# A windowed-attention stack: query norms in the exponential's scale, work moved between engines, a new order

### Which function is being tuned?

```python
def shift_token(t):                       # second half of the channels from the token before
    t1, t2 = jnp.split(t, 2, axis=-1)
    t2 = jnp.pad(t2, ((0, 0), (1, 0), (0, 0)))[:, :-1]
    return jnp.concatenate([t1, t2], axis=-1)

def l2norm(t):
    return t / jnp.clip(jnp.linalg.norm(t, axis=-1, keepdims=True), 1e-12)

def _layer(x, wqkv, qs, ksc, wo, lg, lb, w1, b1, w2, b2):      # DEPTH = 2 of these
    h = shift_token(x)
    q, k, v = jnp.split(h @ wqkv, 3, axis=-1)                   # 8 heads of 64 each
    ...
    q = l2norm(q) * qs
    k = l2norm(k) * ksc
    q, k = rotary_xpos(q, k)          # q * cos * scale + rotate_half(q) * sin * scale; k with 1 / scale
    o = local_attention(q, k, v)      # windows of 64 tokens, each with the window before; softmax(8 * q k^T)
    x = x + o @ wo
    h = shift_token(x)
    mu = h.mean(-1, keepdims=True)
    var = h.var(-1, keepdims=True)
    h = (h - mu) / jnp.sqrt(var + 1e-05) * lg + lb
    a, g = jnp.split(h @ w1 + b1, 2, axis=-1)
    return x + (a * jax.nn.gelu(g, approximate=False)) @ w2 + b2

x = x + global_attention(layernorm(layernorm(x)))   # 16 heads of 64, ALiBi bias, the first stage
x = x + layers(layernorm(x))                        # the second stage
```

### What was edited?

The queries are no longer scaled by their inverse norms before the transposition. The mask is added to the unscaled scores, VectorE keeps the plain maximum of each row beside the row's inverse norm and a constant -1 in `rn`, a new small reduction per half unit (`fold`) multiplies the three into `shift`, and the exponential takes the inverse norm as its scale and `shift` as its bias. GpSimd's scaling of the queries goes; the scaling of the keys (`scale_keys`) and the layer norm's scaling (`normalise`) go from VectorE to GpSimd; the copy of the transposed keys (`take_keys`) goes from VectorE to ScalarE. `root_step` keeps one value per norm where it wrote four copies, and `rn` has four buffers instead of two. The order of calls is new on all engines.

```diff
@@ -588,16 +588,16 @@
         return dve.tensor_scalar(work[:, :, 0].bitcast(I32), work[:, :, 1].bitcast(I32), -0.5, RSQRT_GUESS,
                                  ALU.mult, ALU.add)
     if i == 2:
-        return dve.tensor_reduce(work[:, :, 3], work[:, :, 0:2], AX.X, ALU.mult)
+        return dve.tensor_reduce(work[:, :, 4], work[:, :, 0:2], AX.X, ALU.mult)
     if i == 3:
-        return dve.reciprocal(work[:, :, 3], work[:, :, 3])
+        return dve.reciprocal(work[:, :, 4], work[:, :, 4])
     if i == 4:
-        return dve.tensor_reduce(work[:, :, 2], work[:, :, 0:4:3], AX.X, ALU.add)
+        return dve.tensor_reduce(work[:, :, 2], work[:, :, 0:5:4], AX.X, ALU.add)
     if i == 5:
-        return dve.tensor_reduce(work[:, :, 7], work[:, :, 1:3], AX.X, ALU.mult)
+        return dve.tensor_reduce(work[:, :, 5], work[:, :, 1:4], AX.X, ALU.mult)
     if i == 6:
-        return dve.reciprocal(work[:, :, 3:7], work[:, :, 7:8].broadcast_to([P, work.shape[1], 4]))
-    return dve.tensor_reduce(rn, work[:, :, 2:7], AX.X, ALU.add)
+        return dve.reciprocal(work[:, :, 5], work[:, :, 5])
+    return dve.tensor_reduce(rn, work[:, :, 2:6:3], AX.X, ALU.add)
 class StackNorm(NamedTuple):
@@ -655,11 +655,11 @@
...
-    root = sb("root", [P, 2 * FH + NB, 8])
-    rn = sb("rn", [P, 2, 2 * FH + NB])
+    root = sb("root", [P, 2 * FH + NB, 6])
+    rn = sb("rn", [P, 4, 2 * FH + NB, 3])
...
     biased = sb("biased", [P, 2, 2, FPAIR, P])
-    negmax = sb("negmax", [P, 2, 2, FPAIR])
+    shift = sb("shift", [P, 2, 2, FPAIR])
...
@@ -739,7 +740,7 @@
...
-    PAIRS = range(-1, 20)
+    PAIRS = range(-2, 13)
     with nc.Block() as block:
@@ -773,11 +774,11 @@
                 sp.dma_start(out_dram[:, j::NT, :], X[:, j::NT, :]).then_inc(stored, 16)
             for K in PAIRS:
-                move_values(2 * K + 1)
-                move_values(2 * K + 2)
-                shift_tokens(2 * K - 1)
+                move_values(2 * K + 3)
+                move_values(2 * K + 4)
                 shift_tokens(2 * K)
-                store(K - 12)
+                store(K - 3)
+                shift_tokens(2 * K + 1)
             sp.wait_ge(stored, 16 * NT)
         @block.gpsimd
@@ -825,14 +826,27 @@
             def rotate_keys(n):
                 rotate(n, k_raw, k_cos, k_sin, k_cosined, k_sined, k_rotated)
-            def scale_queries(n):
-                if not 0 <= n < U:
-                    return
-                pool.wait_ge(q_rotated, n + 1)
+            def scale_keys(n):
+                if not 0 <= n < U:
+                    return
+                pool.wait_ge(k_rotated, n + 1)
                 pool.wait_ge(rn_stepped, root_steps(n + 1))
-                v = heads(q_raw[:, n % 2])
-                nc.gpsimd.tensor_tensor(v, v, rn[:, n % 2, 0:FH].rearrange("p (h o) -> p h o", o=1)
-                                        .broadcast_to([P, FH, DH]), ALU.mult).then_inc(q_scaled, 1)
+                v = heads(k_raw[:, n % 2])
+                nc.gpsimd.tensor_tensor(v, v, rn[:, n % 4, FH:2 * FH, 0:1].broadcast_to([P, FH, DH]), ALU.mult)\
+                    .then_inc(k_scaled, 1)
+
+            def normalise(m):
+                if not 0 <= m < M:
+                    return
+                t, r = NB * m % TILES, m % 2
+                n = NB * (m + 2) + 1
+                pool.wait_ge(rn_stepped, root_steps(n + 1))
+                if m >= 2:
+                    pool.wait_ge(xs_turned, m - 1)
+                for i in range(NB):
+                    ins = nc.gpsimd.tensor_scalar(xs[:, r, i, :], XH[:, t + i, :], mv[:, r, i, 0:1],
+                                                  rn[:, n % 4, 2 * FH + i, 0:1], ALU.subtract, ALU.mult)
+                ins.then_inc(xs_ready, 1)
             def scale_probs(n, h):
                 if not 0 <= n < U:
@@ -850,21 +864,22 @@
                 nc.gpsimd.tensor_tensor(X[:, j::NT, :], X[:, j::NT, :], H[:, t:t + NB, :], ALU.add).then_inc(summed, 1)
             for K in PAIRS:
-                scale_probs(2 * K - 1, 1)
-                rotate_queries(2 * K + 1)
-                rotate_keys(2 * K + 1)
-                scale_probs(2 * K, 0)
-                cosine_keys(2 * K + 2)
-                scale_queries(2 * K + 1)
-                scale_probs(2 * K, 1)
-                cosine_queries(2 * K + 2)
-                rotate_queries(2 * K + 2)
-                add_input(K - 2)
-                rotate_keys(2 * K + 2)
-                scale_queries(2 * K + 2)
-                cosine_queries(2 * K + 3)
-                scale_probs(2 * K + 1, 0)
-                cosine_keys(2 * K + 3)
+                add_input(K - 4)
+                cosine_queries(2 * K - 1)
+                scale_probs(2 * K - 3, 0)
+                scale_probs(2 * K - 3, 1)
+                rotate_keys(2 * K - 1)
+                rotate_queries(2 * K - 1)
+                normalise(K - 3)
+                scale_keys(2 * K - 1)
+                cosine_keys(2 * K)
+                cosine_queries(2 * K)
+                scale_probs(2 * K - 2, 0)
+                rotate_queries(2 * K)
+                rotate_keys(2 * K)
+                scale_probs(2 * K - 2, 1)
+                scale_keys(2 * K)
+                cosine_keys(2 * K + 1)
         @block.tensor
         def _(pe):
@@ -940,7 +955,7 @@
             def turn_queries(n):
                 if not 0 <= n < U:
                     return
-                pe.wait_ge(q_scaled, n + 1)
+                pe.wait_ge(q_rotated, n + 1)
                 if n % 2:
                     if n < 15:
@@ -1088,33 +1103,33 @@
                 ins.then_inc(down_done, 1)
             for K in PAIRS:
-                mix(2 * K - 4)
+                project_values(2 * K - 2)
+                turn_normed(K - 4)
+                turn_tokens(2 * K - 1)
+                turn_keys(2 * K - 3)
+                turn_queries(2 * K - 3)
+                project_out(2 * K - 5)
+                turn_probs(2 * K - 4, 0)
+                scores(2 * K - 3)
+                hidden(K - 4, 0)
+                project_queries(2 * K - 1)
+                project_keys(2 * K - 1)
+                hidden(K - 4, 1)
+                hidden(K - 4, 2)
+                turn_probs(2 * K - 4, 1)
                 turn_queries(2 * K - 2)
                 down(K - 4)
                 turn_keys(2 * K - 2)
+                mix(2 * K - 4)
+                project_values(2 * K - 1)
+                turn_tokens(2 * K)
                 turn_probs(2 * K - 3, 0)
-                turn_tokens(2 * K)
-                project_values(2 * K - 1)
                 scores(2 * K - 2)
+                project_queries(2 * K)
+                project_keys(2 * K)
                 turn_probs(2 * K - 3, 1)
                 project_out(2 * K - 4)
-                project_queries(2 * K)
-                project_keys(2 * K)
                 mix(2 * K - 3)
-                turn_normed(K - 3)
-                turn_probs(2 * K - 2, 0)
-                turn_tokens(2 * K + 1)
-                project_out(2 * K - 3)
-                project_values(2 * K)
-                hidden(K - 3, 0)
-                turn_keys(2 * K - 1)
-                turn_queries(2 * K - 1)
-                hidden(K - 3, 1)
-                turn_probs(2 * K - 2, 1)
-                project_queries(2 * K + 1)
-                hidden(K - 3, 2)
-                scores(2 * K - 1)
-                project_keys(2 * K + 1)
         @block.scalar
         def _(act):
@@ -1135,6 +1150,15 @@
                 nc.scalar.activation(qT[:, n % 2], q_ps[:].rearrange("p (c t) -> p c t", c=FPAIR), ACT.Copy)\
                     .then_inc(qT_ready, 1)
+            def take_keys(n):
+                if not 0 <= n < U:
+                    return
+                l, j, s = unit(n)
+                act.wait_ge(k_turned, n + 1)
+                both = kT[:, s].rearrange("p c a u k -> p c (a u k)").rearrange("p c (a k) -> p c a k", a=2)
+                nc.scalar.activation(both[:, :, :, j * W:(j + 1) * W],
+                                     k_ps[:].rearrange("p (c a k) -> p c a k", c=FPAIR, a=2), ACT.Copy)\
+                    .then_inc(kT_ready, 1)
             def copy_queries(n):
                 if not 0 <= n < U:
@@ -1182,10 +1206,10 @@
             def exponential(n, h):
                 if not 0 <= n < U:
                     return
+                act.wait_ge(folded, 2 * n + h + 1)
                 for p in range(FPAIR):
-                    act.wait_ge(biased_done, 2 * FPAIR * n + FPAIR * h + p + 1)
                     nc.scalar.activation(prob[:, n % 2, h, p, :], biased[:, n % 2, h, p, :], ACT.Exp,
-                                         bias=negmax[:, n % 2, h, p:p + 1], scale=-1.0,
+                                         bias=shift[:, n % 2, h, p:p + 1], scale=rn[:, n % 4, 2 * p + h, 0:1],
                                          accum_out=sums[:, n % 2, h, p:p + 1]).then_inc(exp_done, 1)
             def take_mixed(n):
@@ -1219,30 +1243,32 @@
```

(196 more changed lines are left out.)

### What did one profiled run look like?

The page is one execution under the profiler, slowest core; times in us unless marked ns, Lnnn a source line. Parts: engine busy times, 40 slices in busy tenths (PEclk is TensorE's granted clock), DMA queues, the critical chain, the costliest instruction groups (busy, mean ns, idle before and its releaser), DMA issues. The chain is left out here.

```text
span 476.8 us, 9477 instructions; the slowest of 8 cores (472.3 to 476.8 us)
## 1 busy us (share of the span) xinstructions
PE 421.4 (88%) x3032; PEld 261.9 (55%) x3032; DVE 338.4 (71%) x1193; ACT 314.8 (66%) x825; POOL 143.5 (30%) x133
## 2 busy tenths in 40 slices
PE   0999999999999999999998477869898999898766
PEld 0335445445445465545465255648676777777654
DVE  4267555666665655677752978888999999998741
ACT  1687667667767565757741356857988889897631
POOL 0000004000000000000000558777778787787300
PEclk9999999999999999999999568897999999999987
DMA  7102322112111011101100021020101202020010
GB/s 214 50 3 76 76 59 49 39 27 53 34 27 44 14 35 44 46 14 33 45 24 22 1 45 24 7 51 13 34 20 29 52 7 56 3 45 19 7 34 22
DMA packets 22017, 17.87 MB, mean 37 GB/s; under 512 B 11300, under 2 KB 16336, under 8 KB 21968
## 3 DMA queue, kind: packets, MB, share of 16 engines
q1 hardware_dynamic: 21968, 17.26, 14.2%
HBM read 11.94 MB, written 0.59 MB: 26 GB/s over the span
## 5 line engine op out<-in xcount | busy, mean ns | idle before, releaser
L409 ACT ACTIVATE prob<-biased,negmax 128x512 f32<-128x512 f32 x128 | 91.3, 714 | 46.2 <-DVE negmax L478 45.9
L478 DVE CUSTOM_DVE_ANT_0 biased<-sc_ps,dist 128x512 f32<-128x512 f32 x128 | 81.1, 687 | 36.3 <-PE sc_ps L238 36.3
L249 PEld LDWEIGHTS pt_ps<-ident,prob 128*128 128x128 f32 x512 | 57.0, 141 | 43.3 <-issue 22.3
L488 DVE COPY PT<-pt_ps 128x512 f32<-128x512 f32 x64 | 44.2, 691 | 49.8 <-PE pt_ps L249 49.8
L249 PE MATMUL pt_ps<-ident,prob 128*128 128x128 f32 x512 | 68.7, 277 | 1.3 <-ACT PT L417 1.3
L238 PE MATMUL sc_ps<-kT,qT 64*128 64x512 f32 x256 | 64.7, 617 | 0.0
L266 PE MATMUL o_ps<-PT,V 128*64 128x512 f32 x256 | 62.2, 605 | 0.0
L1187 ACT ACTIVATE w_prob<-w_biased,w_negmax 128x128 f32<-128x128 f32 x128 | 49.9, 397 | 16.1 <-DVE w_negmax L1297 16.1
L786 POOL MEMSET w_kT<- 128x512 f32 x1 | 0.5, 524 | 185.3 <-POOLq L170 185.3
L417 ACT ACTIVATE PT<-pt_ps 128x512 f32<-128x512 f32 x64 | 38.0, 594 | 22.2 <-PE pt_ps L249 22.1
L841 POOL TENSOR_TENSOR w_prob<-w_prob,w_rinv 128x512 f32<-128x512 f32 x32 | 36.3, 1133 | 41.4 <-DVE w_rinv L1306 41.4
(11 more groups left out here) (156 smaller groups left out, 875.6 us busy)
## 6 DMA issues: line engine op xcount, KB each, us to landing
Rs<-r_rows SPq DMA_DIRECT2D x32, 128.0 KB, 3.0
w_V_even<-w_V SPq DMA_DIRECT2D x28, 128.0 KB, 2.3
thirds<-in_L_ffn_wqkv_dram SPq DMA_DIRECT2D x6, 256.0 KB, 3.4
r_rows<-rinvT SPq DMA_DIRECT2D x64, 1.0 KB
l_rope<-in_c_rope_dram SPq DMA_DIRECT2D x2, 512.0 KB, 5.3
l_w<-in_L_ffn_w_dram SPq DMA_DIRECT2D x2, 341.0 KB
X<-in_x_dram SPq DMA_DIRECT2D x2, 256.0 KB, 3.8
wqkv<-in_L_attn_Wq_dram SPq DMA_DIRECT2D x1, 512.0 KB, 5.2
```

Source lines behind the costliest of these rows:

```text
L249: ins = nc.tensor.transpose(pt_ps[:, h, q * P:(q + 1) * P], prob[:, g % 2, NT * h + q, k * P:(k + 1) * P], ident[:])
L409: nc.scalar.activation(prob[:, g % 2, i, :], biased[:, n % BIASED, :], ACT.Exp, bias=negmax[:, n:n + 1], scale=-1.0, accum_out=sums[:, g, ...
L478: nc.vector.tensor_tensor_reduce(out=biased[:, n % BIASED, :], in0=sc_ps[:, n % SC_BANKS, :], in1=dist[:, c:c + S], scale=slope(head), sca ...
L488: nc.vector.tensor_copy(PT[:, 1, n % PTN, :], pt_ps[:, 1, :]).then_inc(pt_copied[1], 1)
```

### How fast was the old version?

| what | value |
|---|---|
| time, median of 3 | 478.95 us (478.3 to 480.66) |
| profiled execution, its own time | 478.58 us |
| span of its slowest core | 476.8 us (all cores 472.3 to 476.8) |
| PE busy | 421.4 us (88%) |
| PEld busy | 261.9 us (55%) |
| DVE busy | 338.4 us (71%) |
| ACT busy | 314.8 us (66%) |
| POOL busy | 143.5 us (30%) |

### What did the forecast say?

The prediction took VectorE to bound the second stage; with about 30 us off it, ScalarE and TensorE would bind. A period 5 to 7% shorter over about 180 us, some 11 us off 478.9, gave 468 us, range 457 to 479.

### What happened to the run time?

The edit cost 1.0% of the run time.

The changed kernel takes 484.62 us (median of four runs), against 478.9 us. One of the four fell into a slower state, in which the cores of one die were granted a clock of 0.80 to 0.82 where the others had about 0.96 (537.74 us), and the ratios and all times from here on leave such runs out: the other three, 483.27 to 485.6 us, have a median of 483.64 us. The ratio to the kernel before is 1.0102, with a 95% interval of 1.0067 to 1.0136. It is slower by about 1%. The profiled execution of the kernel after took 485.6 us, with a span of 483.8 us on its slowest core.

A forecast was written before the change was run, and what follows sets the result against it.

The forecast's parts named there:

- the sum of ScalarE: Second stage: 16 key copies at 0.594 us add 9.5 us to ScalarE, which then needs 27.9 of 30 us.
- gain of 11 us: Second stage: a period 5 to 7% shorter over about 180 us, some 11 us, with fill and drain roughly unchanged.
- VectorE's 98.6%: Second stage: VectorE, busy 29.58 us of a steady 30 us, sets the pace, so work leaving it lies on the path.
- VectorE's relief: Second stage: work moved off VectorE and a narrower reciprocal, less 32 folds, take about 30 of its 183.6 us.
- The fold: VectorE, second stage: 32 added small reductions at about 0.18 us each, 6 us.
- the narrower reciprocal: VectorE: the root's last reciprocal, one value per norm instead of four, costs 0.18 instead of 0.55 us, some 5 us saved.
- GpSimd's layer norm: GpSimd, second stage: 16 pieces of layer norm at VectorE's 0.61 us, an estimated 10 us.
- The other side: Second stage: the new order adds waits of some 3 us a round and fill, about 485 us; chance of slower 0.13.

### Why was the prediction wrong?

**The cause.** The forecast was 468 us and the kernel took 484.6, 1% more than before instead of 2% less. The main cause is the exponential's scale. Before, it was the constant -1; after, it is the row's inverse norm, one value per partition read from a tensor. Each of the 128 exponentials of the stage takes 491 instead of 397 ns, and ScalarE is busy with them for 61.6 instead of 49.9 us. With a constant in its place, and all else as changed, the kernel took 475.3 us: a ratio to the kernel before of 0.9928 where the whole change has 1.0102, so some 8 us less. With the tensor operand alone added to the kernel before, that kernel took 487.7 us, a ratio of 1.0177, so some 8.5 us more. Two edits from opposite sides give the same price. The Trainium skill has this figure: "ScalarE: Activation LUTs", section "What ACT_TABLE_LOAD costs", says that every per-partition pointer operand of an activation adds about 93 ns. The trace agrees: 91 to 94 ns by the groups' means. The folding of the norms into the scale spared GpSimd 16 scalings of 1.04 us and paid with 128 times 94 ns, 12 us, on ScalarE, where all four groups of exponentials of a round (one pass of the loop, two units) stood on the chain of waits.

**The failed step: the sum of ScalarE.** The prediction gave ScalarE 9.5 us more, for 16 copies of the transposed keys, and took the exponentials at their old price. ScalarE's busy time in the stage rose by 18.5 us, from 148.55 to 167.06. The copies were priced rightly (593 ns); the missing term was the exponential. Scaled as the prediction scaled it, ScalarE would need 26.19 x 167.06 / 148.55 = 29.5 of 30 us, and not 27.9. By that sum, too, no gain of 11 us was to be had. The diff showed the new operand, and the sum passed over it.

**The step behind it: reading VectorE's 98.6% as the limit.** The prediction held that VectorE set the pace because it was busy for 29.58 of 30 us, and that 30 us less for it would set the stage free until ScalarE or TensorE filled up. The chain of waits shows instead engines that wait for one another in a ring, in fixed orders, where the length of a step on the ring counts whatever the busy shares are. The kernel before had 13% of ScalarE idle, and still its round went from about 21.5 to 22.6 us when nothing but the exponentials changed, by 91 ns each. In reverse, the copies of the keys cost ScalarE 0.96 us a round, and with them back on VectorE an undisturbed round still lasted 22.43 us against 22.46: one of the two had lain where ScalarE waited for TensorE anyway, and the time of the other turned into a wait. It is not an engine's total but the place of the work that counted.

**What VectorE's relief was worth.** Without the operand's cost the whole change gives 475.3 us, a ratio of 0.9928 (0.9899 to 0.9956): a gain of some 3.5 us where 11 were forecast, though VectorE is busy for 18 us less in the stage than before (165.66 against 183.60). That shortfall is the other half of the distance from 468 to 484.6 us. A steady round takes 21.28 us where it took 21.4 to 21.6, about 1% less where 5 to 7% were forecast. Two of the moves off VectorE do pay: on that kernel, the copy of the keys put back on VectorE cost some 5 us, in part by a stall of VectorE behind GpSimd, and the layer norm's scaling put back some 3 us, at the places in the order that were tried. Together that is more than the whole change gains, so either the two overlap or something else in the change takes back a part. The folds and the new order as a whole were not tried apart from the rest, and which it is stays open. What then holds the round at 21.28 us was not settled either. Its chain of waits goes through ScalarE, GpSimd and TensorE in turn, but 1.6 us a round less on GpSimd, with the layer norm on VectorE, made the round longer (22.2 us).

**What was priced rightly, and what not.** The fold (161 ns against an assumed 180) and the copy (593 ns against 594) came out; the narrower reciprocal took 236 ns, where 180 were assumed and 545 measured before, and GpSimd's layer norm 12.6 us instead of 10. VectorE's net relief was 14 us and not 30. Some 8 us of the gap is the first step of the inverse root, a small `tensor_scalar` whose line the change does not touch: it took 1050 ns on average where it had taken 247, and in the chain of waits of the slowest core it was held up twice, for 3.4 and 3.3 us, in rounds that lasted 24.2 instead of 22.5 us. The rest of the gap was not traced. With that step made a reduction, which takes 0.18 us, the kernel took 482.8 us, a ratio of 1.0086 against 1.0102: of the loss it explains some 0.8 us by these ratios, which is within the noise.

**The other side, named with the wrong reason.** The prediction named 485 us as its other side, for an exponential that waits for four maxima, the norms and a fold, and for query and key banks that ScalarE would hold, with new waits of some 3 us a round. The time came, by luck; the reason did not. ScalarE's idle time ahead of the exponentials fell from 16.1 to 2.7 us in the stage: ScalarE did not wait longer for them, they took longer. A bank that ScalarE holds did cost TensorE new waits, 8.3 us between 300 and 450 us where it had been 0.4, but it is the bank of the mixed values, and with a constant scale these waits fall to 4.0 us. The round grew by 1 us and not by 3.

### What carries over to other kernels?

Before a constant operand becomes a per-partition tensor, price the instruction anew and count how often it runs: here 94 ns on each of 128 exponentials cost some 8 us, more than the 3.5 us that the rest of the change gained. A busy share of 98% names a candidate for the limit, not the limit; follow the chain of waits once round the loop, and see which engines' steps stand on it, before a saving is booked or a cost waved through. Where two edits from opposite sides (take the part out of the new kernel, put it alone into the old one) give the same price, as here 8 and 8.5 us, the cause is settled.

### What did the hardware show?

A small VectorE instruction can be held up across several GpSimd instructions. In the timeline after, the first step of the inverse root, which takes 0.15 us when nothing holds it up, starts at 351.85 us, and GpSimd runs three instructions one on the heels of the other:

```profile
351.85 3.48 DVE L588 TENSOR_SCALAR w_root<-w_root 128x16 int32<-128x16 int32 x1
```

```profile
351.75 1.07 POOL L855 TENSOR_TENSOR w_prob<-w_prob,w_rinv 128x512 f32<-128x512 f32 x1
352.74 1.31 POOL L821 TENSOR_TENSOR w_q_raw<-w_q_cos,w_q_sin 128x512 f32<-128x512 f32 x1
353.97 1.31 POOL L821 TENSOR_TENSOR w_k_raw<-w_k_cos,w_k_sin 128x512 f32<-128x512 f32 x1
```

The step ends at 351.85 + 3.48 = 355.33 us, just after the last of the three (353.97 + 1.31 = 355.28). One round later on the same core it came 0.12 us after the same GpSimd instruction (376.07 against 375.95 us) and took 0.95 us, to the end of that one alone, though GpSimd's next two followed as closely. Most hold-ups of this step were of about 1 us, on the other cores too, and what makes one last through three instructions is open. A reduction put in its place never took over 0.19 us. The Trainium skill, "SBUF — State Buffer", section "Who interferes with whom", says that a `tensor_scalar` of VectorE in a two-port mode and GpSimd lock a shared pair of ports for a whole instruction each, while a `tensor_reduce` never contends. No view here shows the mode of this `tensor_scalar`; that it ends with GpSimd's instructions, and that the reduction does not wait, agrees. The trace adds that the wait may last through three instructions in a row and not end with the first. The other new figure is GpSimd's layer norm: 799 ns for a 128x128 piece, against 614 on VectorE before, where single pieces took from 0.34 to 1.07 us.
